# The last strip: three of POOL's subtractions given to VectorE, and seven matmuls on constants in TensorE's last two gaps

## The chip, the cores and the metric

The kernel runs on the eight cores of one Trainium2 chip. Each core works on four of the 32 images, with no exchange between cores. A core has five engines with queues of their own: TensorE (PE, matmuls into PSUM), VectorE (DVE), ScalarE (ACT), GpSimd (POOL) and SyncE (SP, which issues the DMAs here). Each queue is strictly in order; engines wait for each other through semaphores. The metric is the device time of the slowest core in microseconds (us), the median of several executions; lower is better.

## The reference

Input x has 32 images of 64 channels, 112 x 112, f32. Two layers, each with a residual:

```python
# layer 0: group norm, then a 3x3 convolution with weights sign(w) * alpha
x = x + _L0_conv_ref(_gn(x), L0_conv_weight, L0_conv_alpha)
# layer 1: group norm, then
x = x + _L1_conv_ref(_gn(x), L1_conv_w_in, L1_conv_w_dw, L1_conv_fft_filt, L1_conv_w_out)

def _L1_conv_ref(x, w_in, w_dw, fft_filt, w_out):
    h = jnp.einsum('oc,bchw->bohw', w_in, x)               # 64 -> 256 channels
    hp = h.reshape(b, c, hh // P, P, ww // P, P).transpose(0, 1, 2, 4, 3, 5)
    f = jnp.fft.rfft2(hp) * fft_filt                       # in patches of 8 x 8
    hp = jnp.fft.irfft2(f, s=(P, P))
    h = hp.transpose(0, 1, 2, 4, 3, 5).reshape(b, c, hh, ww)
    h = lax.conv_general_dilated(h, w_dw, (1, 1), 'SAME', feature_group_count=c, ...)   # depthwise 3x3
    x1, x2 = jnp.split(h, 2, axis=1)
    g = jax.nn.gelu(x1, approximate=False) * x2
    return jnp.einsum('oc,bchw->bohw', w_out, g)           # 128 -> 64 channels
```

## The kernel before, in words

A core handles its four images as two pairs; the 64 channels of the two images of a pair fill the 128 partitions. A pair is cut into 14 strips of 8 rows, and a strip into 7 blocks of 8 x 16 pixels (two patches each). Everything is one flat program of constants: each engine has its own list of steps, written out by hand in its own function, and the loop is a pipeline over steps t in which the strip at the front is transformed to the spectrum, the strip one step back (`MID`) is filtered and evaluated, the one two steps back (`UP`) is interpolated and gated, and the one three steps back (`OUT`) is projected and stored. So the order of work is nothing but the order of these hand-written lists plus the semaphores.

For a strip in its middle stage, and for each image of the pair, the 7 blocks are taken in four groups (`GROUPS`: groups 0, 1 and 2 have two blocks, group 3 has one). For each group there is this chain:

- TensorE: `evaluated`, f32 matmuls to the 121 nodes of a fast convolution (line 1125), into PSUM;
- VectorE: `weighted`, times the depthwise weights, PSUM to `v32` in SBUF (line 851), 1024 columns (512 for group 3). `v32` has three buffers that the groups share, so a weighting waits until the low half of the group that last had its buffer has been taken;
- ScalarE: `high_nodes`, `v32` rounded to f16 as `v_hi` (line 609);
- POOL: `low_nodes`, `v32` minus `v_hi`, as f16 in `v_lo` (line 502). It waits for the rounding.

The order of the groups is 3, 2, 1, 0 for image 0 and 3, 0, 1, 2 for image 1.

Then comes the upper stage. TensorE's `interpolated` (line 1144) multiplies `v_hi` and `v_lo` by the constants `c_ext`, 32 matmuls for one half of the 256 channels of one image: half 0 goes to the GELU, half 1 to the factor. VectorE's `carried0` (line 862) adds what the strip before left in two edge rows, ScalarE's `gelu` (line 623) takes the GELU, VectorE's `gated` adds the edge rows of half 1 (line 871) and multiplies (line 877), TensorE's `projected` (line 1160) applies `w_out` in f32, in two halves q of the width, and VectorE's `residual` (line 836) adds the result to X, which SP then stores.

Last come the steps behind the loop, which have nothing left to overlap with. The last strip is number 13 of the second pair (`LAST`). Its middle stage is the only step of the last pass of the loop; behind it VectorE has, in this order: residual 0 of strip 12, `carried0` of image 0 of strip 13, residual 1 of strip 12, `gated` of image 0, `carried0` of image 1, `gated` of image 1, and the two residuals of strip 13. TensorE has: projection 0 of strip 12, interpolation of image 0 half 0, projection 1 of strip 12 (which waits for residual 0 of strip 12), image 0 half 1 (which waits for the GELU of image 0, as it writes over the same PSUM), image 1 half 0, image 1 half 1 (which waits for the GELU of image 1), and both projections of strip 13. ScalarE has the two GELUs, behind the last roundings.

Of the kernel before, what the change touches and what calls it, by code (L numbers as in the profile page):

```python
# [8 lines left out]
ALU = mybir.AluOpType  # L9
# [83 lines left out]
def build(nc, x, conv_w, alpha, w_in, w_dw, filt, w_out, forward, pick, pair, apart, identity, nodes, taps, ext, out):  # L93
# [59 lines left out]
    with ctx:  # L153
# [74 lines left out]


        LAST = (PAIRS - 1, STRIPS - 1)  # L230
        Y_last = PS[:, BANK_P:BANK_P + YB, 0:EXT * YC].rearrange("p b (r c) -> p b r c", c=YC)
        Z_last = PS[:, BANK_P + YB, :]
        gel_last = hf[:].rearrange("p i k c -> p (i k c)")[:, 0:YB * WIN * YC].rearrange("p (b r c) -> p b r c", b=YB, c=YC)
# [52 lines left out]
        dve_conv = sem("dve_conv")  # L286
        dve_hf = sem("dve_hf")
        dve_v = [sem("dve_vA"), sem("dve_vB")]
        dve_c0 = sem("dve_c0")
        dve_c1 = sem("dve_c1")  # L290
        dve_y1 = sem("dve_y1")
# [18 lines left out]
        def folded(n, j):  # L310

            at = n * STRIPS + j
            if at < FIRST:
                return dma_fold[0], FOLD
            return dma_fold[at % 2], FOLD * (at // 2 + 1 - at % 2)

        def item(b, t, lag, prev, front):

# [150 lines left out]
        @block.gpsimd  # L469
        def _(pool):  # L470
            nc.gpsimd.memset(m_half[:], -0.5).then_inc(pool_zero, 1)
            for edge in (0, PITCH - 1):
                nc.gpsimd.memset(halves[:, :, :, :, edge:edge + 1], 0.0).then_inc(pool_zero, 1)
            pool.wait_ge(pool_zero, N_ZERO)

            def rstd_x(n):

                pool.wait_ge(dve_grpx, n * 4 + 3)
                nc.gpsimd.tensor_tensor(rstdx[n][:], vex[n][:], m_half[:], ALU.pow).then_inc(pool_rstdx, 1)

            def rstd_1(n):

                pool.wait_ge(dve_grp1, n * 4 + 3)
                nc.gpsimd.tensor_tensor(rstd1[:], ve1[:], m_half[:], ALU.pow).then_inc(pool_rstd1, 1)

            def low_strip(n, j):

                pool.wait_ge(act_shi, n * STRIPS + j + 1)
                nc.gpsimd.tensor_tensor(halves[:, j % 2, 1, :, 1:1 + W], n32[:, j % 2],  # L489
                                        halves[:, j % 2, 0, :, 1:1 + W], ALU.subtract).then_inc(pool_slo, 1)  # L490

            def spectrum_low(n, s):

                pool.wait_ge(act_xh, n * STRIPS + s + 1)
                nc.gpsimd.tensor_tensor(xf_halves[:, 1], xf[:], xf_halves[:, 0], ALU.subtract).then_inc(pool_xl, 1)  # L495

            def low_nodes(b, s, img, grp):

                k0, k1 = GROUPS[grp]
                at = V_ORDER[kind(b, s)][img].index(grp)  # L500
                pool.wait_ge(act_vhi[img], 4 * (b * STRIPS + s) + at + 1)
                nc.gpsimd.tensor_tensor(v_lo[:, img, :, k0:k1, :], v32[:, V_BUF[kind(b, s)][img][grp], :, 0:k1 - k0, :],  # L502
                                        v_hi[:, img, :, k0:k1, :], ALU.subtract).then_inc(pool_vlo[img], 1)

            def image(n, prev, front, more):

                for t in range(0 if n else 1, STRIPS if front else MID):
                    mid = item(n, t, MID, prev, front)
                    if more and CONV_FROM <= t <= CONV_TO:
                        for j in NORM_STEPS[t]:  # L510
                            low_strip(n + 1, j)
                        if mid:
                            for grp in V_ORDER["conv"][0]:
                                low_nodes(mid[0], mid[1], 0, grp)
                        if front:
                            spectrum_low(n, t)
                        if mid:
                            for grp in V_ORDER["conv"][1]:
                                low_nodes(mid[0], mid[1], 1, grp)
                    else:  # L520
                        if more and t == GROUP1_STEP:
                            rstd_1(n + 1)
                        if mid:
                            low_nodes(mid[0], mid[1], 0, 3)
                        if more and t == FILL_STEP:
                            low_strip(n + 1, EARLY)
                        if mid:
                            low_nodes(mid[0], mid[1], 0, 2)
                            low_nodes(mid[0], mid[1], 0, 1)
                        if front:  # L530
                            spectrum_low(n, t)
                        if mid:
                            low_nodes(mid[0], mid[1], 0, 0)
                            for grp in V_ORDER["plain"][1]:
                                low_nodes(mid[0], mid[1], 1, grp)

            rstd_x(0)
            for j in range(FIRST, STRIPS):
                low_strip(0, j)
            rstd_x(1)  # L540
            for j in range(len(EARLY_BANKS) - 1):
                low_strip(1, j)
            rstd_1(0)
            for j in range(len(EARLY_BANKS) - 1, FILL[0] + 1):
                low_strip(1, j)
            spectrum_low(0, 0)
            for j in range(FILL[0] + 1, EARLY):
                low_strip(1, j)
            for n in range(PAIRS + 1):
                image(n, n > 0, n < PAIRS, n + 1 < PAIRS)  # L550
# [200 lines left out]
        def _(dve):  # L751
# [95 lines left out]
            def weighted(b, s, img, grp, bank):  # L847
# [5 lines left out]
                    PS[:, bank:bank + 2, 0:(k1 - k0) * C2].rearrange("p i (k c) -> p i k c", c=C2),  # L853
                    smul[:].unsqueeze(1).unsqueeze(1).broadcast_to([128, 2, k1 - k0, C2]), ALU.mult).then_inc(dve_v[img], 1)

            def carried0(b, s, img):

                edge = y_of(b, s, img)[:, :, 0:2, :]
                if s:
                    dve.wait_ge(pe_y, 4 * (b * STRIPS + s) + 2 * img + 1)  # L860
                    dve.wait_ge(act_y0, y_free(b, s - 1, img))
                    nc.vector.tensor_tensor(edge, edge, carry[:, img, 0], ALU.add).then_inc(dve_c0, 1)
# [17 lines left out]
            def image(n, prev, front, more):  # L880

                for t in range(0 if n else 1, STRIPS if front else MID):
# [57 lines left out]
                    else:  # L940
# [39 lines left out]
                        if mid:  # L980
                            dve.wait_ge(pool_vlo[0], 4 * i + 2)
                            weighted(b, s, 1, 3, BANK_Q)
                        if more and t == FILL_STEP:
                            stats_1(n + 1, FILL[2])
                        if more and t == GROUP1_STEP:
# [4 lines left out]
                        if up:  # L990
                            gated(up[0], up[1], 1)
                        if mid:
                            dve.wait_ge(pool_vlo[0], 4 * i + 4)
                            weighted(b, s, 1, 1, BANK_Q)
                            dve.wait_ge(pool_vlo[1], 4 * i + 1)
                            weighted(b, s, 1, 2, BANK_P)

            def weights():

# [58 lines left out]
        def _(pe):  # L1058
# [70 lines left out]
            def interpolated(b, s, img, half, part=range(4)):  # L1129

                i = b * STRIPS + s
                opened = set()
                for at, grp in enumerate(V_ORDER[kind(b, s)][img]):
                    if half == 0:
                        pe.wait_ge(act_vhi[img], 4 * i + at + 1)
                        pe.wait_ge(pool_vlo[img], 4 * i + at + 1)
                    for patch in range(2 * GROUPS[grp][0], 2 * GROUPS[grp][1]):
                        for v in (v_hi, v_lo):
                            col = patch * P
                            while col < patch * P + EXT:  # L1140
                                b0 = col // YC
                                end = min(patch * P + EXT, (b0 + 1) * YC)
                                if at in part:
                                    last = nc.tensor.matmul(  # L1144
                                        y_of(b, s, img)[:, b0, :, col - b0 * YC:end - b0 * YC],
                                        v[:, img, patch % 2, patch // 2, half * HC:(half + 1) * HC],
                                        c_ext[:, :, col - patch * P:end - patch * P], start=b0 not in opened,
                                        stop=at == 3 and patch == 2 * GROUPS[grp][1] - 1 and v is v_lo, skip_group_check=True)
                                opened.add(b0)
                                col = end  # L1150
                if 3 in part:
                    last.then_inc(pe_y, 1)
# [220 lines left out]
            for n in range(PAIRS + 1):  # L1373
                image(n, n > 0, n < PAIRS, n + 1 < PAIRS)

            b, s = LAST
            i = b * STRIPS + s
            pe.wait_ge(dve_out, 2 * i - 2)
# [6 lines left out]
            interpolated(b, s, 0, 1)  # L1385
            pe.wait_ge(dve_v[1], 4 * i + 4)
            interpolated(b, s, 1, 0)
            pe.wait_ge(act_y0, y_free(b, s, 1))
            interpolated(b, s, 1, 1)
            pe.wait_ge(dve_out, 2 * i)  # L1390
            for q in range(2):
                projected(b, s, q)
# [29 lines left out]
```

## Time and profile before

| | before |
|---|---|
| time, median of 3 runs | 776.46 us (775.26 to 777.38) |
| span of the profiled execution (core 7, the slowest) | 773.5 us |
| spans of the eight cores | 769.8 to 773.5 us |
| TensorE busy | 683.7 us, 88% |
| VectorE busy | 590.6 us, 76% |
| POOL busy | 519.3 us, 67% |
| ScalarE busy | 440.8 us, 57% |

The profile is that of one execution; for this one only the span is known, from the first to the last instruction. Beside the runs' median it is 2.96 us shorter. Times in it are us from the span's start unless marked ns. PEclk is the clock granted to TensorE, as a share of its full 2.4 GHz.

### The profile page before, as it was taken

What the parts mean: (1) busy time and instruction counts of PE and PEld (TensorE: products, weight loads), DVE (VectorE), ACT (ScalarE), POOL (GpSimd) and SP (SyncE); (2) the same over time, 40 slices, a digit from 0 to 9 for tenths busy, and PEclk for the clock granted to TensorE, in tenths of its full rate; (3) what the DMA queues carried; (4) which work ended last, traced back from release to release, by engine and by line L of the source; (5) the groups of instructions that cost most, each with busy time, mean ns of one, the idle gap of its engine ahead of it and who ended that gap; (6) DMA issues with size and microseconds to landing.
All of it is one profiled execution on the core that took longest, in us unless ns stands there. A gap on an engine that the chain in (4) does not pass through costs nothing.

```text
span 773.5 us, 17504 instructions; the slowest of 8 cores (769.8 to 773.5 us)
## 1 busy us (share of the span) xinstructions
PE 683.7 (88%) x7164; PEld 437.3 (57%) x7164; DVE 590.6 (76%) x725; ACT 440.8 (57%) x552; POOL 519.3 (67%) x289
## 2 busy tenths in 40 slices
PE   0169999999999999998999999999999999999985
PEld 0036665565556565566566655665565655665553
DVE  4859757777777888867768887777778887787784
ACT  0146553567655655855646556666556656666552
POOL 0035444787777777967657778887777778887772
PEclk9999999999999999999999999999999999999998
DMA  9888543111111141123121111111111111111101
GB/s 273 256 230 214 130 105 85 31 26 46 48 48 38 41 140 49 38 74 84 26 59 48 39 49 25 52 47 48 49 41 40 41 50 25 50 49 48 50 25 51
DMA packets 26470, 55.49 MB, mean 72 GB/s; under 512 B 5046, under 2 KB 20248, under 8 KB 26392
## 3 DMA queue, kind: packets, MB, share of 16 engines
q1 hardware_dynamic: 26392, 54.38, 25.7%
q8 instruction: 58, 0.95, 0.5%
q14 instruction: 20, 0.16, 0.1%
HBM read 15.59 MB, written 12.85 MB: 37 GB/s over the span
## 4 chain that ended last, share of the span: by engine, by line
PE 33%; POOL 24%; DVE 19%; ACT 8%; DMA 8%; issue 7%; SPq 1%; DVEq 0%; POOLq 0%
POOL v_lo L502 17%; PE PS L1125 8%; PE PS L1087 7%; DVE v L851 7%; PE PS L1115 7%; PE PS L1144 7%; POOL xf_halves L495 6%; DMA S<-halves 4%; DVE g L877 3%; DVE X L836 3%; ACT v_hi L609 3%; DMA X<-in_x 3%; DVE hf L843 2%; POOL halves L489 2%; PE PS L1104 1%
## 5 line engine op out<-in xcount | busy, mean ns | idle before, releaser
L502 POOL TENSOR_TENSOR v_lo<-v,v_hi 128x512 f16<-128x512 f32 x224 | 418.2, 1891 | 149.7 <-ACT v_hi L609 149.7
L609 ACT ACTIVATE v_hi<-v 128x512 f16<-128x512 f32 x224 | 206.4, 944 | 172.4 <-DVE v L851 123.1
L851 DVE TENSOR_TENSOR v<-PS,smul 128x512 f32<-128x512 f32 x224 | 241.1, 1088 | 81.0 <-PE PS L1125 60.5
L1125 PE MATMUL PS<-hf,c_nodes 64*128 64x512 f32 (+1 forms) x896 | 213.3, 575 | 2.2 <-DVE v L851 2.2
L1144 PEld LDWEIGHTS PS<-c_ext,v_hi 128*128 128x128 f16 x1792 | 143.4, 97 | 87.5 <-ACT carry L629 39.9
L1144 PE MATMUL PS<-c_ext,v_hi 128*128 128x100 f16 (+2 forms) x1792 | 160.0, 203 | 24.8 <-ACT carry L629 20.7
L1144 PE MATMUL PS<-c_ext,v_lo 128*128 128x100 f16 (+2 forms) x1792 | 158.9, 202 | 0.0
L1144 PEld LDWEIGHTS PS<-c_ext,v_lo 128*128 128x128 f16 x1792 | 139.7, 97 | 0.3
L843 DVE TENSOR_TENSOR hf<-PS,mult 128x1024 f32<-128x1024 f32 (+1 forms) x112 | 119.4, 1087 | 9.2 <-PE PS L1115 8.5
L1087 PE MATMUL PS<-S,csign 128*64 128x448 f16 (+2 forms) x1068 | 101.5, 349 | 13.2 <-DMA S<-halves 11.7
L1115 PE MATMUL PS<-win_hi,xf_fold 128*128 128x256 f16 x392 | 90.5, 273 | 11.4 <-DVE hf L843 7.3
L1125 PEld LDWEIGHTS PS<-hf,c_nodes 64*128 64x128 f32 x896 | 72.0, 185 | 48.4 <-issue 18.3
L1087 PEld LDWEIGHTS PS<-S,csign 128*64 128x64 f16 x1068 | 65.4, 112 | 49.9 <-issue 14.9
L1115 PE MATMUL PS<-win_lo,xf_fold 128*128 128x256 f16 x392 | 90.2, 272 | 0.0
L489 POOL TENSOR_TENSOR halves<-n,halves 128x896 f16<-128x896 f32 x26 | 47.6, 1830 | 48.5 <-ACT halves L568 48.5
L877 DVE TENSOR_TENSOR g<-PS,gel 128x912 f32<-128x912 f32 (+2 forms) x55 | 60.8, 1106 | 8.6 <-PE PS L1144 1.5
L568 ACT ACTIVATE halves<-X,norm 128x896 f16<-128x896 f32 x28 | 31.5, 1129 | 55.2 <-DVE norm L779 28.3
L1160 PE MATMUL PS<-g,wout_sb 128*64 128x448 f32 (+2 forms) x224 | 56.8, 587 | 2.3 <-DVE g L877 1.9
L1104 PEld LDWEIGHTS PS<-c_fwd,xT 128*128 128x128 f32 x392 | 45.9, 191 | 21.4 <-ACT xT L585 19.3
L495 POOL TENSOR_TENSOR xf_halves<-xT,xf_halves 128x896 f16<-128x896 f32 x28 | 53.0, 1893 | 6.7 <-ACT xf_halves L599 6.7
L819 DVE SCALAR_TENSOR_TENSOR X<-PS,alpha_sb,X 128x896 f32<-128x896 f32 x28 | 32.2, 1150 | 32.2 <-PE PS L1087 32.0
L585 ACT ACTIVATE xT<-PS 128x896 f32<-128x896 f32 x28 | 25.7, 918 | 52.2 <-PE PS L1096 52.2
(58 smaller groups left out, 555.6 us busy)
## 6 DMA issues: line engine op xcount, KB each, us to landing
xf_fold<-xf_halves SPq DMA_DIRECT2D x112, 112.0 KB, 2.2
S<-halves SPq DMA_DIRECT2D x104, 114.0 KB, 2.3
X<-in_x SPq DMA_DIRECT2D x12, 896.0 KB, 10.0
out_x<-X SPq DMA_DIRECT2D x23, 448.0 KB, 2.6
X<-in_x SPq DMA_DIRECT2D x4, 448.0 KB, 14.7
out_x<-X SPq DMA_DIRECT2D x3, 392.0 KB, 2.5
out_x<-X SPq DMA_DIRECT2D x2, 504.0 KB, 2.7
S<-halves SPq DMA_DIRECT2D x4, 228.0 KB, 4.2
```

What stands on the lines that cost most here:

```text
L489: nc.gpsimd.tensor_tensor(halves[:, j % 2, 1, :, 1:1 + W], n32[:, j % 2], halves[:, j % 2, 0, :, 1:1 + W], ALU.subtract).then_inc(pool_slo, 1)
L495: nc.gpsimd.tensor_tensor(xf_halves[:, 1], xf[:], xf_halves[:, 0], ALU.subtract).then_inc(pool_xl, 1)
L502: nc.gpsimd.tensor_tensor(v_lo[:, img, :, k0:k1, :], v32[:, V_BUF[kind(b, s)][img][grp], :, 0:k1 - k0, :], v_hi[:, img, :, k0:k1, :], ALU. ...
L609: nc.scalar.activation(v_hi[:, img, :, k0:k1, :], v32[:, V_BUF[kind(b, s)][img][grp], :, 0:k1 - k0, :], ACT.Copy).then_inc(act_vhi[img], 1)
L843: nc.vector.tensor_tensor(hf[:, :, k0:k1, :], PS[:, bank:bank + 2, 0:(k1 - k0) * C2].rearrange("p i (k c) -> p i k c", c=C2), mult[:].unsq ...
L851: nc.vector.tensor_tensor(v32[:, V_BUF[kind(b, s)][img][grp], :, 0:k1 - k0, :], PS[:, bank:bank + 2, 0:(k1 - k0) * C2].rearrange("p i (k c ...
L877: nc.vector.tensor_tensor(g[:, img, r0:r1, :].rearrange("p r (b c) -> p b r c", c=YC), y_of(b, s, img)[:, :, r0:r1, :], gel_of(b, s, img)[ ...
L1087: last = nc.tensor.matmul(PS[r * C:(r + 1) * C, bank + h, i0 * W:(i0 + m) * W], csign[:, tap, :], S[:, r, row:row + m, 1 + dx:1 + dx + W], ...
L1115: last = nc.tensor.matmul(PS[:, bank + r, (k - k0) * C2:(k - k0 + 1) * C2], xf_fold[:, r, k, :], win[:], start=part == 0, stop=part == 1)
L1125: last = nc.tensor.matmul(PS[:, bank + side, 0:(k1 - k0) * C2], c_nodes[half, :], hf[half, img, k0:k1, :].rearrange("p k c -> p (k c)"), s ...
L1144: last = nc.tensor.matmul(y_of(b, s, img)[:, b0, :, col - b0 * YC:end - b0 * YC], v[:, img, patch % 2, patch // 2, half * HC:(half + 1) * HC],
L1160: last = nc.tensor.matmul(z_of(b, s, q)[img * C:(img + 1) * C, 0:(r1 - r0) * HALF_W], wout_sb[:], g[:, img, r0:r1, 1 + q * HALF_W:1 + (q + ...
```

## The change

Two things, both only in the last strip. First, three of its eight low-half subtractions (`LAST_SHARED`, as pairs of image and group: (0, 0), (1, 0), (1, 2)) are skipped in POOL's list and put into VectorE's, with a semaphore of their own, `dve_vlo`; TensorE and VectorE wait for that one where they waited for POOL's. Second, `kept_warm` runs f32 matmuls of a constant identity and the constant table `mult` (128x128 by 256 columns) into a PSUM bank that the last projection writes over later: four behind the interpolation of image 1 half 0, three behind image 1 half 1. Nothing reads their result.

```diff
+        LAST_SHARED = ((0, 0), (1, 0), (1, 2))
...
+        def low_nodes_done(b, s, img, grp):
+
+            at = V_ORDER[kind(b, s)][img].index(grp)
+            if shared(b, s, img, grp):
+                return dve_vlo, LAST_SHARED.index((img, grp)) + 1
+            before = sum(shared(b, s, img, other) for other in V_ORDER[kind(b, s)][img][:at])
+            return pool_vlo[img], 4 * (b * STRIPS + s) + at + 1 - before
...  POOL, low_nodes:
+                if shared(b, s, img, grp):
+                    return
...  VectorE:
+            def low_nodes(b, s, img, grp):
+
+                if not shared(b, s, img, grp):
+                    return
+                k0, k1 = GROUPS[grp]
+                at = V_ORDER[kind(b, s)][img].index(grp)
+                dve.wait_ge(act_vhi[img], 4 * (b * STRIPS + s) + at + 1)
+                nc.vector.tensor_tensor(v_lo[:, img, :, k0:k1, :], v32[:, V_BUF[kind(b, s)][img][grp], :, 0:k1 - k0, :],
+                                        v_hi[:, img, :, k0:k1, :], ALU.subtract).then_inc(dve_vlo, 1)
...
                             weighted(b, s, 1, 3, BANK_Q)
+                            low_nodes(b, s, 0, 0)
...
-                            dve.wait_ge(pool_vlo[0], 4 * i + 4)
+                            dve.wait_ge(*low_nodes_done(b, s, 0, 0))
                             weighted(b, s, 1, 1, BANK_Q)
+                            low_nodes(b, s, 1, 0)
                             dve.wait_ge(pool_vlo[1], 4 * i + 1)
                             weighted(b, s, 1, 2, BANK_P)
+                            low_nodes(b, s, 1, 2)
...  TensorE, interpolated:
-                        pe.wait_ge(pool_vlo[img], 4 * i + at + 1)
+                        pe.wait_ge(*low_nodes_done(b, s, img, grp))
...
+            def kept_warm(times):
+
+                for _ in range(times):
+                    nc.tensor.matmul(PS[:, BANK_P + YB, 0:C2], c_id[:, 0:HC], mult[:], start=True, stop=True)
...
             interpolated(b, s, 1, 0)
+            kept_warm(4)
             pe.wait_ge(act_y0, y_free(b, s, 1))
             interpolated(b, s, 1, 1)
+            kept_warm(3)
             pe.wait_ge(dve_out, 2 * i)
```

VectorE's queue in the last strip, before, from the weighting of group 3 of image 1 (`v32<-PS,smul`) to the carry addition of image 0 (`PS<-PS,carry`, the second one); `act_vhiA` and `act_vhiB` are the roundings of image 0 and 1:

```order
L851 TENSOR_TENSOR v32<-PS,smul 128x2x256 [waits pe_vB,pool_vloA]
L851 TENSOR_TENSOR v32<-PS,smul 128x1024 [waits pe_vB,pool_vloA]
L871 TENSOR_TENSOR PS<-PS,carry 128x3x76 [waits act_c1,pe_y]
L877 TENSOR_TENSOR g<-PS,gel 128x3x8x38 [waits dve_c1,pe_out,act_y0]
L851 TENSOR_TENSOR v32<-PS,smul 128x1024 [waits pe_vB,pool_vloA]
L851 TENSOR_TENSOR v32<-PS,smul 128x1024 [waits pe_vB,pool_vloB]
L836 TENSOR_TENSOR X<-PS,X 128x8x56 [waits pe_out]
L862 TENSOR_TENSOR PS<-PS,carry 128x3x76 [waits act_y0,pe_y]
```

The same stretch of VectorE's queue after the change (the lines have moved, line 867 is the weighting, 879 the new subtraction):

```order
L867 TENSOR_TENSOR v32<-PS,smul 128x2x256 [waits pe_vB,pool_vloA]
L879 TENSOR_TENSOR v_lo<-v32,v_hi 128x2x512 [waits act_vhiA]
L867 TENSOR_TENSOR v32<-PS,smul 128x1024 [waits pe_vB,pool_vloA]
L897 TENSOR_TENSOR PS<-PS,carry 128x3x76 [waits act_c1,pe_y]
L903 TENSOR_TENSOR g<-PS,gel 128x3x8x38 [waits dve_c1,pe_out,act_y0]
L867 TENSOR_TENSOR v32<-PS,smul 128x1024 [waits pe_vB,dve_vlo]
L879 TENSOR_TENSOR v_lo<-v32,v_hi 128x2x512 [waits act_vhiB]
L867 TENSOR_TENSOR v32<-PS,smul 128x1024 [waits pe_vB,pool_vloB]
L879 TENSOR_TENSOR v_lo<-v32,v_hi 128x2x512 [waits act_vhiB]
L852 TENSOR_TENSOR X<-PS,X 128x8x56 [waits pe_out]
L888 TENSOR_TENSOR PS<-PS,carry 128x3x76 [waits act_y0,pe_y]
```

Three subtractions stand in it now; two of them lie ahead of the residual of strip 12 and the carry addition of image 0, and the last one follows directly on the weighting of its own group.

TensorE's queue at the end, after the change, from the last matmuls of image 1's half 1 (line 1173) through the new ones (line 1408) to the last projections (line 1189):

```order
L1173 MATMUL PS<-c_ext,v_hi 128x10x10
L1173 MATMUL PS<-c_ext,v_lo 128x10x10
L1408 MATMUL PS<-mult,c_id 128x256 x3
L1189 MATMUL PS<-g,wout_sb 64x504 [waits dve_y1,dve_out]
L1189 MATMUL PS<-g,wout_sb 64x504
L1189 MATMUL PS<-g,wout_sb 64x504 [waits dve_y1]
L1189 MATMUL PS<-g,wout_sb 64x504
```

The three stand where the queue had nothing between the interpolation and the wait for the gate; the four stand in the same way ahead of the first matmul of image 1's half 1, which waits for the GELU.

## Rows read from the trace of the kernel before

**Rows 1.** The page: its first line, TensorE's busy time, its granted clock in slices.

```profile
span 773.5 us, 17504 instructions; the slowest of 8 cores (769.8 to 773.5 us)
...
PE 683.7 (88%) x7164; PEld 437.3 (57%) x7164; DVE 590.6 (76%) x725; ACT 440.8 (57%) x552; POOL 519.3 (67%) x289
...
PEclk9999999999999999999999999999999999999998
```

**Rows 2.** The chain of waits, core 7: start us, us, what.

```profile
757.57 1.46 PE PS L1144 x32
...
762.24 1.93 PE PS L1144 x32
```

**Rows 3.** Timeline of VectorE, core 7: start, us, operation, idle before.

```profile
748.65 0.69 DVE L851 TENSOR_TENSOR v<-PS,smul 128x512 f32<-128x512 f32 x1 [0.44 <-PE PS L1125]
750.10 1.22 DVE L851 TENSOR_TENSOR v<-PS,smul 128x1024 f32<-128x1024 f32 x1 [0.76 <-POOL v_lo L502]
751.60 0.40 DVE L871 TENSOR_TENSOR PS<-PS,carry 128x228 f32<-128x228 f32 x1 [0.28 <-PE PS L1144]
...
753.16 2.35 DVE L851 TENSOR_TENSOR v<-PS,smul 128x1024 f32<-128x1024 f32 x2
755.42 0.62 DVE L836 TENSOR_TENSOR X<-PS,X 128x448 f32<-128x448 f32 x1
755.95 0.40 DVE L862 TENSOR_TENSOR PS<-PS,carry 128x228 f32<-128x228 f32 x1
...
759.59 1.23 DVE L877 TENSOR_TENSOR g<-PS,gel 128x1026 f32<-128x1026 f32 x1
760.73 0.39 DVE L862 TENSOR_TENSOR PS<-PS,carry 128x228 f32<-128x228 f32 x1
764.19 0.40 DVE L871 TENSOR_TENSOR PS<-PS,carry 128x228 f32<-128x228 f32 x1 [3.07 <-PE PS L1144]
...
769.77 0.68 DVE L836 TENSOR_TENSOR X<-PS,X 128x504 f32<-128x504 f32 x1 [1.00 <-PE PS L1160]
```

**Rows 4.** Timeline of ScalarE, core 7.

```profile
754.41 2.19 ACT L609 ACTIVATE v_hi<-v 128x1024 f16<-128x1024 f32 x2 [0.77 <-DVE v L851]
756.50 1.01 ACT L623 ACTIVATE gel<-PS 128x1026 f32<-128x1026 f32 x1
```

**Rows 5.** Timeline of POOL, core 7.

```profile
752.36 7.44 POOL L502 TENSOR_TENSOR v_lo<-v,v_hi 128x512 f16<-128x512 f32 x4 [0.20 <-ACT v_hi L609]
```

**Rows 6.** Timeline of TensorE, core 7.

```profile
756.09 0.99 PE L1160 MATMUL PS<-g,wout_sb 128*64 128x448 f32 x4 [0.32 <-DVE X L836]
...
759.70 0.21 PE L1144 MATMUL PS<-c_ext,v_lo 128*128 128x100 f16 x1
759.95 0.20 PE L1144 MATMUL PS<-c_ext,v_hi 128*128 128x100 f16 x1
...
762.24 0.22 PE L1144 MATMUL PS<-c_ext,v_hi 128*128 128x100 f16 x1 [1.76 <-ACT hf L623]
...
766.10 3.63 PE L1160 MATMUL PS<-g,wout_sb 128*64 128x504 f32 x8 [1.95 <-DVE g L877]
```

**Rows 7.** Timeline of VectorE at the start of the kernel, core 7.

```profile
31.81 2.09 DVE L791 TENSOR_TENSOR halves<-n,halves 128x896 f16<-128x896 f32 x2
...
35.12 0.43 DVE L1004 TENSOR_TENSOR win_lo<-v,win_hi 128x256 f16<-128x256 f32 x1
```

**Rows 8.** Timeline of TensorE, an earlier strip, core 7.

```profile
723.27 1.80 PE L1104 MATMUL PS<-c_fwd,xT 128*128 128x128 f32 x14
```

**Rows 9.** Windows of 1 us, TensorE, core 7: busy, PEclk, DMA share, GB/s.

```profile
763.00:764.00 1.00, 1.00 (x18) 0.50 0.00 0
769.00:770.00 1.00, 0.73 (x2) 0.59 0.00 0
```

**Rows 10.** Windows of 1 us, TensorE, core 5.

```profile
766.00:767.00 1.00, 0.62 (x4) 0.96 0.00 0
```

**Rows 11.** Timeline of VectorE, core 3.

```profile
764.10 0.40 DVE L871 TENSOR_TENSOR PS<-PS,carry 128x228 f32<-128x228 f32 x1 [3.56 <-PE PS L1144]
```

More of the change, by code:

```diff
@@ L288, in build @@
         dve_v = [sem("dve_vA"), sem("dve_vB")]
+        dve_vlo = sem("dve_vlo")
         dve_c0 = sem("dve_c0")
@@ L315, in folded, with shared @@
             return dma_fold[at % 2], FOLD * (at // 2 + 1 - at % 2)
+        def shared(b, s, img, grp):
+            return (b, s) == LAST and (img, grp) in LAST_SHARED
+        def low_nodes_done(b, s, img, grp):
[4 more added lines that the diff above has]
+            return pool_vlo[img], 4 * (b * STRIPS + s) + at + 1 - before
         def item(b, t, lag, prev, front):
```

## The prediction

> **What bounds the kernel now.** I read the page first: TensorE is busy 88% of the span and its granted clock is full in every slice but the last [rows 1]. An edit confined to the last strip can't move that 88%; what it can move is the tail, so everything below is about the last 25 us. Its first line gives the eight cores: 769.8 to 773.5 us, so none is far from the slowest, which is the one profiled (core 7). Its span is 773.5 us; no device time of that one execution stands beside it, and the median of the three timed runs is 776.46, 2.96 above the span. I work out the change against the span and carry the difference over to the median.
>
> Next, the chain of waits. Near the end it is a single line handed from engine to engine: interpolation of image 0 (second half) from 757.57, interpolation of image 1 (second half) from 762.24, and behind them the last projections, from 766.10 [rows 2, 6]. Then the timelines of VectorE, ScalarE, POOL and TensorE, to see what stands ahead of each link [rows 3 to 6].
>
> Here is how the links before 757.57 hang together. VectorE does its last two weightings (groups 1 and 2 of image 1) back to back from 753.16, 2.35 us for the two, so their starts lie about 1.13 apart; then the residual at 755.42 and the carry addition of image 0 at 755.95, done at 756.35 [rows 3]. ScalarE rounds the two groups to f16 (754.41, 2.19 for two) and starts the GELU of image 0 at 756.50, right when its own roundings end; the GELU also needs that carry addition, which was ready 0.15 earlier [rows 4]. TensorE's interpolation waits for this GELU. POOL's last four subtractions end at 752.36 + 7.44 = 759.80 [rows 5].
>
> Is POOL on this path? Twice somebody waits for it in this stretch. VectorE's weighting at 750.10 stands 0.76 idle for it [rows 3]. And inside the interpolation of image 1, whose matmuls otherwise start 0.04 to 0.05 apart, TensorE pauses from 759.70 to 759.95: the next patches read the low half that POOL finishes at 759.80 [rows 5, 6]. Those 0.2 us are covered, though: the carry addition that follows on VectorE, at 760.73, starts 1.14 after the gating multiplication at 759.59, which is the spacing of two operations in a queue, so it came when VectorE was free and not when TensorE was [rows 3]. POOL holds nobody on the path; the VectorE queue carries every link.
>
> **The change part by part.**
>
> *Three subtractions leave POOL.* This could free the wait of 0.76 at 750.10, and doesn't: what VectorE waits for there is the subtraction of group 1 of image 0, which POOL keeps. POOL's last group then ends about 757.7 (it starts its copy of image 1's group 1 once ScalarE has rounded it, about 755.5, and takes a quarter of 7.44 or a bit more). The pause of 0.2 in the interpolation goes, but it was covered. Worth 0 us.
>
> *The same three enter VectorE's queue.* Nearest rows for the price: the same kind of operation, 896 wide with both inputs in SBUF, took 2.09 for two, and one 256 wide 0.43 [rows 7]. Two of 896 start 1.00 apart; the slope of (2.09 + 0.09)/2 = 1.09 against 0.43 is 0.66 per 640 columns, so 1024 columns cost 1.22 alone, and about 1.13 in a queue, the spacing that the weightings of 1024 show. POOL's own price for one is about 2.1. One by one:
>
> First, group 0 of image 0, after the weighting at 748.65: 749.25 to 750.4. VectorE idles there for 0.76 anyway; the next weighting slips from 750.10 to 750.4, and the carry addition behind it waits for TensorE until 751.60 as before. Cost 0.
>
> Second, group 0 of image 1, between the last two weightings. There is no idle time: 753.16 + 1.13 = 754.29 it starts, and the last weighting moves to 755.42. Cost 1.13.
>
> Third, group 2 of image 1, right behind that last weighting. It waits for ScalarE to round the very group just weighted. The weighting ends 755.42 + 1.22 = 756.64, the rounding (2.19/2 = 1.10) 757.77, and only then does the subtraction start, until about 758.95. VectorE is in order, so the residual and the carry addition stand behind it: the residual moves from 755.42 to 758.9, the carry addition from 755.95 to 759.43, done 759.83. Cost of the third: 1.1 waiting and 1.13 working, with the second some 3.45 to 3.5 in all.
>
> Who waits for these two? The GELU of image 0: 759.87 to 760.9 instead of 756.50 to 757.52, +3.37. And TensorE's projection of the strip before, from 756.09 to 759.57. TensorE has nothing else: it ended the interpolation ahead of it at 756.09 - 0.32 = 755.77, so an idle gap of 0.32 becomes one of 3.8 us [rows 6].
>
> *The clock of TensorE.* The tail of before shows what gaps do: after 1.76 idle before 762.24 the granted clock fell to 0.50, in full so from 763 to 764, that is from 2.4 to 1.2 GHz [rows 6, 9]. It cost: that interpolation took 1.93 instead of the 1.46 of the one before; the projections took 3.63, against 2 x 0.99 x 504/448 = 2.2 for two of the full-clock ones less 0.1 of overlap, say 2.07. So before pays 0.47 + 1.56 = 2.03 on core 7 [rows 2, 6]. Core 3, whose clock fell earlier, gives the price of an interpolation wholly at half clock: the carry addition behind it waited 3.56 instead of 3.07, so 1.93 + 0.49 = 2.42 [rows 3, 11].
>
> A gap of 3.8 us is twice the longest of these rows, 1.95, so I take it that the clock falls at or before the projection at 759.57. From there TensorE works with hardly a pause. How soon the clock is back, two rows bound: core 5 has 0.96 during 766 to 767, inside its last projections, while core 7 was still near half during 769 to 770, at the end of its 3.63 us of them [rows 9, 10]; some 3 to 4 us of work, then, and I estimate the return at 763.0 to 765.5. So the projection runs to about 761.2 (3.63/2 x 448/504 = 1.61 rather than 0.99), 0.3 past the GELU; the interpolation of image 0 761.2 to 763.6 (2.42); that of image 1 763.6 to 765.1 or 766.05, middle 765.5. The carry addition of image 1 then starts at 765.5, where before had 760.73: +4.8.
>
> *Seven matmuls on constants.* In order of the program they stand behind image 1's interpolation (four) and behind the last interpolation (three), each 128x128 by 256 columns of f32. Before has f32 matmuls of 128 columns: seven (14 records) in 1.80, so 0.25 each [rows 8]; 256 columns are 0.43 to 0.50, four 1.7 to 2.0, three 1.3 to 1.5; at half clock twice that. The first gap (carry addition, GELU and hand-overs) is 762.24 - 760.73 = 1.51 from the carry addition, so four end 0.1 to 0.5 after the GELU: cost 0.2. The second gap is 1.95: three fit, cost 0 at full clock, 0.6 to 1.0 at half. What they buy is that the last interpolation and projections run at full clock: back come the 2.03.
>
> *The sum.* Carry addition of image 1 at +4.8; with the four matmuls +5.0 at the last interpolation (767.3); it takes 1.46 instead of 1.93, +4.6; projections 2.07 instead of 3.63, +3.0; the last residual and store as before. So 773.5 + 3.0 = 776.5 for the span, and 776.46 + 3.0 = 779.5 for the median. Put together: +3.4 for VectorE's queue, +1.4 for the clock lost in the new gap, +0.2 for the matmuls, -2.0 for the clock kept.
>
> **A resource the trace doesn't show.** No two-input SBUF operation of VectorE runs beside POOL in this trace; the two rows of 896 are from 31.8 us, when POOL had nothing to do. The first added subtraction would lie beside POOL's own from 749.25 to about 750.1, where VectorE's wait for POOL's ends. From below it is 0; from above, if one stood still for the other, 0.8 us, of which 0.7 would reach the carry addition at 751.60 and all behind it. I take 0: the overlap is short, and the only rows for such an operation are those two. The Trainium skill (GPSIMD Engine Reference, Specifications) says that POOL shares its SBUF interfaces with VectorE and contends with VectorE instructions that have two SBUF inputs, which these three have; no run here shows it. By that rule the sum would be nearer 780.2.
>
> **The rivals.**
>
> Held clock: the gap of 3.8 us doesn't bring the clock down, or it is back at once. For it: projections and interpolations lie thick on either side. Against it: gaps half as long sufficed in the last 10 us. Then the GELU ends at 760.9, all +3.37 until the last interpolation, and -2.03 after: +1.3, 777.8.
>
> Subtraction and POOL in each other's way, as above: +3.7, 780.2.
>
> Half clock to the end: the four and three matmuls are then themselves on the path (+1.65 and +0.6), interpolations 2.42, projections 3.63: the last residual would end at about 779 instead of 769.77 + 0.68 = 770.45 [rows 3], +8.6, 785. Against it: TensorE has hardly any idle time after 759.57.
>
> Not slower: VectorE's three subtractions fit in its idle times (it has 0.44 and 0.76 ahead of two weightings, and 3.07 ahead of the carry addition at 764.19) and POOL's chain was the real pace. Then only the kept clock counts: 776.46 - 2.03 = 774.4. It is decided at the carry addition at 755.95: the GELU may start 2.03 later than 756.50 before the gain is used up, so the carry addition, 0.4 ahead of it, 758.1 at the latest. For it the third subtraction would have to be done without waiting for ScalarE's rounding, and the order of VectorE puts it ahead.
>
> **How the numbers follow.** Forecast 0.58 (its own range 778.6 to 780.4: the clock back sooner or later, and a slowest core that isn't always the same one), in each other's way 0.10, held clock 0.17, half clock to the end 0.04, not slower 0.11. About 0.3%, 2.3 us, is what can be told from no change. The forecast at +3.0 is above it by 0.7, so a seventh of it falls within. Slower: 0.50 + 0.10 + 0.04 = 0.64; same: 0.17 + 0.08 = 0.25; faster 0.11. The range, 777.0 to 781.2, takes in held clock and contention and leaves out the other two.
>
> **What would show it.** In the profile after: on VectorE a subtraction of about 1.2 us that starts some 1.1 us after the last weighting has ended, its idle time released by ScalarE's rounding; the GELU of image 0 some 3.4 us later against the weighting of group 1; TensorE idle for 3 to 4 us ahead of the second projection of the strip before, with the granted clock at 0.5 soon after and 1.00 in the last projections, these 2.1 us for both. Wrong would be the forecast if TensorE still waited nowhere for VectorE's third subtraction, if one of them took well over 1.3 us, or if the constants' matmuls ended after the last gate.

## The result, and the profile after

The changed kernel takes 780.73 us in the median of ten runs beside 776.46 before, measured in turn with it; the ratio is 1.0046 with a 95% interval of 1.0027 to 1.0064, so it is slower by 2.1 to 5.0 us. Two of its ten runs and one of before fell into a slower state of the chip (804.6 us and more); they are left out of the ratio, and the median of the other eight is 779.82 beside 776.46. The forecast was 779.5 us, within 777.0 to 781.2.

Spans by core scatter by several us from run to run, before the tail begins. The per-core view of the changed kernel shows it (core, span, mean granted clock):

```profile
core 0: 778.8 us, clock 0.993
core 1: 770.0 us, clock 0.998
core 2: 773.0 us, clock 0.997
core 3: 776.2 us, clock 0.996
```

In the profiled execution of before the cores lay within 3.7 us, here within 8.8, and core 0 reaches the last strip 1.6 us later than core 7 did there (its weighting of group 3 of image 1 starts at 750.24, not 748.65 as in [rows 3]). That part has nothing to do with an edit to the last strip. I therefore read all that follows from one stretch, on all eight cores: from the start of the weighting of image 1's group 3 in the last strip to the end of the last residual. I call it the tail; the rows for it are the first and the last of VectorE's timeline. On core 7 of before it is 769.77 + 0.68 - 748.65 = 21.80 [rows 3], here on core 0 774.26 + 0.68 - 750.24 = 24.70.

| tail, us, on cores 0 to 7 | | median |
|---|---|---|
| before | 21.26, 21.33, 21.34, 22.30, 21.33, 20.94, 21.33, 21.80 | 21.33 |
| changed | 24.70, 24.60, 24.80, 24.69, 24.67, 24.83, 24.72, 25.11 | 24.71 |

The tail is 3.38 us longer, inside the interval of the timed ratio. VectorE's timeline of the changed kernel, core 0 (start, us, line, operation, tiles; in brackets the idle time before it and what ended it; line 879 is the new subtraction, 867 the weighting, 852 the residual, 888 and 897 the carry additions, 903 the gate):

```profile
750.24 0.69 DVE L867 TENSOR_TENSOR v<-PS,smul 128x512 f32<-128x512 f32 x1 [0.44 <-PE PS L1154]
750.85 1.90 DVE L879 TENSOR_TENSOR v_lo<-v,v_hi 128x1024 f16<-128x1024 f32 x1
752.67 1.21 DVE L867 TENSOR_TENSOR v<-PS,smul 128x1024 f32<-128x1024 f32 x1
753.80 0.39 DVE L897 TENSOR_TENSOR PS<-PS,carry 128x228 f32<-128x228 f32 x1
...
755.35 1.22 DVE L867 TENSOR_TENSOR v<-PS,smul 128x1024 f32<-128x1024 f32 x1
756.48 1.22 DVE L879 TENSOR_TENSOR v_lo<-v,v_hi 128x1024 f16<-128x1024 f32 x1
757.61 1.22 DVE L867 TENSOR_TENSOR v<-PS,smul 128x1024 f32<-128x1024 f32 x1
759.95 1.22 DVE L879 TENSOR_TENSOR v_lo<-v,v_hi 128x1024 f16<-128x1024 f32 x1 [1.12 <-ACT v_hi L625]
761.10 0.62 DVE L852 TENSOR_TENSOR X<-PS,X 128x448 f32<-128x448 f32 x1
761.63 0.39 DVE L888 TENSOR_TENSOR PS<-PS,carry 128x228 f32<-128x228 f32 x1
...
767.37 0.39 DVE L888 TENSOR_TENSOR PS<-PS,carry 128x228 f32<-128x228 f32 x1
...
774.26 0.68 DVE L852 TENSOR_TENSOR X<-PS,X 128x504 f32<-128x504 f32 x1 [0.18 <-PE PS L1189]
```

Three things are to be seen. The second and third subtraction take 1.22 each, and VectorE stands idle 1.12 ahead of the third, until ScalarE has rounded the group: the carry addition of image 0 comes 11.39 after the tail's start, in before 755.95 - 748.65 = 7.30. The first subtraction takes 1.90, not 1.22. And the carry addition of strip 12 (line 897) now follows directly on the weighting, with no wait for TensorE: it stands at 3.56 instead of 2.95.

POOL's timeline on the same core has its own subtraction beside the first:

```profile
749.53 2.14 POOL L518 TENSOR_TENSOR v_lo<-v,v_hi 128x1024 f16<-128x1024 f32 x1 [1.08 <-ACT v_hi L625]
...
757.73 2.13 POOL L518 TENSOR_TENSOR v_lo<-v,v_hi 128x1024 f16<-128x1024 f32 x1 [2.62 <-ACT v_hi L625]
```

POOL needs 2.14 for it, as for its last one (2.13), beside which VectorE has no subtraction; it is VectorE that is held up. POOL's last one is over at 759.86, before VectorE's third begins.

TensorE on core 0: first the timeline (x8 are the records of four matmuls), then windows of 1 us (busy, granted clock, DMA).

```profile
761.77 1.34 PE L1189 MATMUL PS<-g,wout_sb 128*64 128x448 f32 x4 [3.82 <-DVE X L852]
...
766.83 1.96 PE L1408 MATMUL PS<-mult,c_id 128*128 128x256 f32 x8
...
770.16 1.53 PE L1408 MATMUL PS<-mult,c_id 128*128 128x256 f32 x6
772.27 1.95 PE L1189 MATMUL PS<-g,wout_sb 128*64 128x504 f32 x8 [0.58 <-DVE g L903]
```

```profile
762.00:763.00 1.00, 1.00 (x4) 0.63 0.00 0
763.00:764.00 1.00, 0.97 (x15) 0.50 0.00 0
764.00:765.00 1.00, 1.00 (x17) 0.50 0.37 151
765.00:766.00 1.00, 1.00 (x19) 0.67 0.76 308
766.00:767.00 1.00, 1.00 (x27) 1.00 0.00 0
```

The gap ahead of the second projection is 3.82 us, on all eight cores. On core 0 the clock then falls to 0.50 and is back within 765 to 766. The last projections take 1.95 instead of 3.63 [rows 6]. The chain of waits shows where the half clock stood on the path and where the full one did (start, us, what):

```profile
763.14 2.53 PE PS L1173 x32
...
768.88 1.46 PE PS L1173 x32
```

The first is the interpolation of image 0 at half clock (1.46 in [rows 2]), the second the last one, which had been 1.93.

### The profile page after: what moved, and what is told of

Same layout as the page of the kernel before. It is cut to its first block, busy times and chain, and to the rows that moved or that the text cites. A ratio compares the mean times of both kernels' runs of the same rounds, so it can differ in the third digit from the quotient of the medians.

```text
span 778.8 us, 17532 instructions; the slowest of 8 cores (770.0 to 778.8 us)
## 1 busy us (share of the span) xinstructions
PE 688.7 (88%) x7178; PEld 440.0 (57%) x7178; DVE 594.6 (76%) x728; ACT 441.0 (57%) x552; POOL 513.2 (66%) x286
## 4 chain that ended last, share of the span: by engine, by line
PE 37%; POOL 23%; DVE 19%; ACT 7%; issue 6%; DMA 6%; SPq 1%; DVEq 0%; POOLq 0%
POOL v_lo L518 17%; PE PS L1116 11%; PE PS L1154 8%; PE PS L1144 7%; PE PS L1173 7%; DVE v L867 7%; POOL xf_halves L509 5%; DVE X L852 3%; DVE g L903 3%; ACT v_hi L625 3%; DMA X<-in_x 2%; DMA S<-halves 2%; DVE hf L859 2%; PE PS L1133 1%; DMA xf_fold<-xf_halves 1%
## 5 line engine op out<-in xcount | busy, mean ns | idle before, releaser
L518 POOL TENSOR_TENSOR v_lo<-v,v_hi 128x512 f16<-128x512 f32 (+1 forms) x221 | 412.0, 1891 | 155.2 <-ACT v_hi L625 155.2
L1173 PE MATMUL PS<-c_ext,v_hi 128*128 128x100 f16 (+2 forms) x1792 | 161.7, 204 | 22.6 <-ACT carry L645 20.7
L639 ACT ACTIVATE gel<-PS 128x912 f32<-128x912 f32 (+2 forms) x55 | 50.1, 911 | 10.4 <-DVE PS L888 10.4
```

The source lines that it names most:

```text
L1173: last = nc.tensor.matmul(y_of(b, s, img)[:, b0, :, col - b0 * YC:end - b0 * YC], v[:, img, patch % 2, patch // 2, half * HC:(half + 1) * HC],
```

## The experiments

All tails are measured as above, on eight cores. The matmuls alone, the subtractions alone and the last version were also timed in five rounds against the kernel before. The others were run once; a single time says nothing at this scatter, so their tails carry the argument.

**The matmuls alone.** The kernel before plus:

```diff
             interpolated(b, s, 1, 0)
+            kept_warm(4)
...
             interpolated(b, s, 1, 1)
+            kept_warm(3)
```

> Tail means: from the start of the weighting of image 1's group 3 in the last strip to the end of the last residual, on each core (before: 20.9 to 22.3 us, median 21.3; after: 24.7 to 25.1). Only the seven matmuls, the subtractions stay on POOL. Theory (the matmuls keep the clock at 2.4 GHz through the last interpolation and the projections, and lie in the gaps): tail 19.8 on every core, the clock 1.00 to the end, time 1.5 to 2 us less than before. Rival (the clock falls all the same, or the matmuls stand in the way): clock 0.50 in the projections, tail 21.3 or more.

Tail 19.64 or 19.65 on every core, the time 774.63 us, ratio 0.9973 (0.9953 to 0.9992): faster than both kernels. VectorE's timeline and a window of TensorE's clock, core 2:

```profile
770.60 0.68 DVE L836 TENSOR_TENSOR X<-PS,X 128x504 f32<-128x504 f32 x1 [1.27 <-PE PS L1160]
771.46 0.68 DVE L836 TENSOR_TENSOR X<-PS,X 128x504 f32<-128x504 f32 x1 [0.18 <-PE PS L1160]
```

```profile
770.00:772.00 2.00, 1.42 (x8) 1.00 0.00 0
```

The wait for the last projection is 0.18 instead of 1.00 [rows 3] and the clock 1.00 to the end. The scatter of 20.94 to 22.30 between the cores is gone too: it was the clock, which fell at different moments. The median core gains 1.69.

**The subtractions alone.** The changed kernel without both `kept_warm` lines.

> Only the three subtractions move to VectorE, no matmuls are added. Theory (the subtractions cost 4.0 at image 0's GELU, of which 0.6 is the slow first one, and the clock another 1.1 ahead of it and some 1.5 to 2 at the end): tail 26.2 to 26.7, time 4.5 to 5.5 us more than before. Rival (the extra matmuls are what costs): tail as before, 21.3, or little more.

Tail 25.47 to 26.24, median 25.70; time 781.68 us, ratio 1.0072 (1.0047 to 1.0098). The direction is the theory's and so is the time, 5.3 more than the 776.41 of before in these rounds, but the median tail lies 0.5 below the range that it gave. The carry addition of image 1 comes at 16.9 to 18.0, in the changed kernel at 17.0 to 17.5. On six cores the clock falls again in the last projections, but too late to cost a full 1.7. On cores 4 and 5 it came back late from the new gap (carry addition at 17.9) and then stayed at 1.00 to the end without any added matmul. Core 2, windows of 2 us:

```profile
770.00:772.00 2.00, 0.24 (x7) 0.93 0.00 0
772.00:774.00 2.00, 1.81 (x6) 0.50 0.00 0
774.00:776.00 2.00, 1.54 (x6) 0.72 0.00 0
```

On that core the projections took 3.35, between the 1.95 and the 3.63 of the other two states. So the matmuls are worth 1.0 beside the subtractions (25.70 against 24.71), 1.7 without them.

**The new gap filled.** The changed kernel plus:

```diff
             interpolated(b, s, 0, 0)
+            pe.wait_ge(dve_v[1], 4 * i + 3)
+            kept_warm(7)
             pe.wait_ge(dve_out, 2 * i - 1)
             projected(b, s - 1, 1)
```

> The changed kernel with seven more such matmuls in the gap of 3.8 us ahead of the second projection of strip 12. Theory (the clock falls because of this gap, and that costs 1.1 us): clock 1.00 throughout, tail 23.6 instead of 24.7 on each core. Rival (the clock isn't what is lost between image 0's GELU and the carry addition of image 1, it is the order of the queues alone): tail 24.7.

Tail 23.61 or 23.62 on every core. TensorE's timeline and window, core 1:

```profile
759.99 3.25 PE L1408 MATMUL PS<-mult,c_id 128*128 128x256 f32 x14
763.97 0.99 PE L1189 MATMUL PS<-g,wout_sb 128*64 128x448 f32 x4 [0.73 <-DVE X L852]
```

```profile
762.00:765.00 3.00, 2.23 (x10) 1.00 0.00 0
```

So 1.10 of the changed kernel's tail is the clock that its own gap took down. The rest, 23.61 against 19.64, is 3.97, and the carry addition of image 0 stands at 11.37 to 11.38 against 7.30, with the GELU bound by it instead of by ScalarE: the queue of VectorE and nothing more.

**The first subtraction one place later.** The changed kernel with:

```diff
                             weighted(b, s, 1, 3, BANK_Q)
-                            low_nodes(b, s, 0, 0)
...
                             weighted(b, s, 1, 0, BANK_P)
+                            low_nodes(b, s, 0, 0)
```

> The changed kernel with VectorE's first subtraction one place later, behind the weighting that waits for POOL, where POOL has nothing to do. Theory (it took 1.90 instead of 1.22 because POOL's own subtraction ran beside it): 1.22 now, tail within 0.2 of 24.7, since it now stands ahead of the carry addition of strip 12. Rival (the first one of a kind is slow, or its inputs are fresh): 1.9 again, and the tail longer by 0.8.

VectorE, core 6:

```profile
752.76 1.22 DVE L867 TENSOR_TENSOR v<-PS,smul 128x1024 f32<-128x1024 f32 x1 [0.76 <-POOL v_lo L518]
753.90 1.22 DVE L879 TENSOR_TENSOR v_lo<-v,v_hi 128x1024 f16<-128x1024 f32 x1
```

It takes 1.22 on all eight cores. The weighting ahead of it waits for POOL's subtraction to end, so here POOL has nothing to do, and the operation is still the first of its kind. Its inputs have lain longer, though, and ScalarE has other work beside it. Two ScalarE rows settle both points: the first is of the changed kernel, core 0, the second of the run below in which the third subtraction stands later, core 2.

```profile
758.86 1.06 ACT L625 ACTIVATE v_hi<-v 128x1024 f16<-128x1024 f32 x1 [1.21 <-DVE v L867]
```

```profile
761.91 1.01 ACT L639 ACTIVATE gel<-PS 128x1026 f32<-128x1026 f32 x1
```

The third subtraction of the changed kernel starts at 759.95, 0.03 after its rounding ended, and takes 1.22: fresh inputs cost nothing. The third one of the other run, from 762.03, lies beside ScalarE's GELU, as the slow one does, and takes 1.23: the GELU costs nothing either. The tail is 24.76 to 24.87 on six cores, as expected, and 25.29 and 25.62 on the other two, where the clock was back later. The slow first subtraction is thus a matter of POOL's own running beside it.

**The third back on POOL.** The changed kernel with `LAST_SHARED = ((0, 0), (1, 0))`.

> Tail as before: from the start of the weighting of image 1's group 3 in the last strip to the end of the last residual (before 21.3, changed kernel 24.7, matmuls alone 19.64). The changed kernel with the third subtraction (image 1, group 2) back on POOL. Theory (of the 3.98 us at image 0's GELU the third costs 1.12 of waiting and 1.13 of work, the second 1.13, the first 0.6): residual 1 place later by only 1.73 against before, GELU of image 0 too, tail 21.4, if the clock holds (gap 2.1 instead of 3.8), up to 22.4 if it doesn't. Rival (POOL's end is what sets the pace once VectorE is relieved of it): image 1's interpolation waits for POOL, tail above 22.4 at full clock.

Tail 21.36 to 21.39 on six cores, 22.53 and 22.58 on cores 3 and 1, where the clock fell. The third costs 2.36 at the carry addition of image 0 (9.02 instead of 11.38) and the clock on top. Core 0, the start of the tail and that carry addition:

```profile
744.14 0.69 DVE L867 TENSOR_TENSOR v<-PS,smul 128x512 f32<-128x512 f32 x1 [0.45 <-PE PS L1154]
...
753.16 0.39 DVE L888 TENSOR_TENSOR PS<-PS,carry 128x228 f32<-128x228 f32 x1
```

POOL's longer list shows nowhere in the tail.

**The third kept on VectorE, but later.** The changed kernel with:

```diff
                             weighted(b, s, 1, 2, BANK_P)
-                            low_nodes(b, s, 1, 2)
...
             residual(b, s - 1, 0)
             carried0(b, s, 0)
+            low_nodes(b, s, 1, 2)
```

> The changed kernel with VectorE's third subtraction moved behind the residual and the carry addition of image 0, everything else kept. Theory (it costs because these two stand behind it, not because VectorE does it): residual at 8.5 instead of 10.85 after the reference weighting, tail 21.4 if the clock holds, up to 22.4 if it doesn't, with the subtraction beside the GELU. Rival (VectorE's load itself is the cost): tail 23.5 or more.

VectorE, core 2:

```profile
759.70 1.22 DVE L867 TENSOR_TENSOR v<-PS,smul 128x1024 f32<-128x1024 f32 x1
760.83 0.61 DVE L852 TENSOR_TENSOR X<-PS,X 128x448 f32<-128x448 f32 x1
761.36 0.39 DVE L888 TENSOR_TENSOR PS<-PS,carry 128x228 f32<-128x228 f32 x1
762.03 1.23 DVE L879 TENSOR_TENSOR v_lo<-v,v_hi 128x1024 f16<-128x1024 f32 x1 [0.28 <-ACT v_hi L625]
```

Tail 21.37 or 21.38 on seven cores and 22.55 on one. The same subtraction on the same engine costs nothing behind the carry addition and 2.36 plus the clock ahead of it. This is the plainest of the runs: it is the place in the queue that costs, not the load.

**The first back on POOL.** The changed kernel with `LAST_SHARED = ((1, 0), (1, 2))`.

> The changed kernel with the first subtraction (image 0, group 0) back on POOL. Theory (it costs 0.6 by running beside POOL's own, nothing else): carry addition of strip 12 at 2.95 as before instead of 3.56, tail 24.1. Rival (POOL's chain with one more in it ends too late and gives the 0.6 back as a wait): tail 24.7.

Both carry additions came 0.6 earlier on every core (2.95 and 10.79 instead of 3.56 and 11.38), as the theory had it. VectorE, core 2:

```profile
750.79 1.22 DVE L867 TENSOR_TENSOR v<-PS,smul 128x1024 f32<-128x1024 f32 x1 [0.75 <-POOL v_lo L518]
752.29 0.40 DVE L897 TENSOR_TENSOR PS<-PS,carry 128x228 f32<-128x228 f32 x1 [0.28 <-PE PS L1173]
```

The tail didn't follow: 23.86, 23.87, 24.11 and 24.13 on four cores, but 24.48 to 24.96 on the other four. The carry addition of image 1 came 6.1 to 6.5 after image 0's on those four, 5.5 to 5.8 on the others. On core 0, one of the four, the half clock lay over more of the interpolations, from within 756 to 758 until within 762 to 764; on core 3, one with 23.87, it was back about 3 us sooner, counted from the tail's start. Core 0:

```profile
756.00:758.00 2.00, 0.74 (x2) 0.62 0.00 0
758.00:760.00 2.00, 2.00 (x19) 0.50 0.00 0
760.00:762.00 2.00, 2.00 (x29) 0.50 0.56 229
762.00:764.00 2.00, 2.00 (x29) 0.68 0.00 0
```

So 0.6 is what the first subtraction costs in the queue, and how much of it reaches the end depends on the clock.

**Four matmuls alone.** The kernel before with `kept_warm(4)` and without the three.

> The kernel before with only the four matmuls in the first gap, none in the second. Theory (the clock falls in the tail only when both gaps come close behind each other; with the first one filled it holds until the last projection has begun): tail 19.6 on most cores, 20.5 at most on some. Rival (each gap alone brings the clock down): projections at 0.50, tail 21.2.

Neither: 19.64 or 19.65 on cores 0, 3 and 6, 20.22 to 20.92 on four, 21.30 on core 2, as long as before. Each theory holds on some cores. Core 0 and core 2:

```profile
764.00:766.00 2.00, 1.66 (x8) 1.00 0.00 0
```

```profile
762.00:764.00 2.00, 1.56 (x4) 0.63 0.00 0
```

With the gap of 1.95 alone left of the two, the clock falls on five cores and not on three in one and the same execution. With the three matmuls in it the tail was 19.64 or 19.65 on all eight.

**A version drawn from these.** One subtraction on VectorE, where it idles, and the links between the two GELUs closer (`interpolated` has `part`, a range of the four groups, as its last argument):

```diff
-        LAST_SHARED = ((0, 0), (1, 0), (1, 2))
+        LAST_SHARED = ((1, 2),)
...  VectorE, in the loop
                             weighted(b, s, 1, 2, BANK_P)
-                            low_nodes(b, s, 1, 2)
...  VectorE, behind the loop
             residual(b, s - 1, 1)
+            low_nodes(b, s, 1, 2)
+            carried0(b, s, 1)
             gated(b, s, 0)
-            carried0(b, s, 1)
...  TensorE, interpolated
-                    if half == 0:
+                    if half == 0 and at in part:
...  TensorE, behind the loop
+            pe.wait_ge(dve_v[1], 4 * i + 4)
+            interpolated(b, s, 1, 0, range(0, 2))
             pe.wait_ge(dve_out, 2 * i - 1)
             projected(b, s - 1, 1)
             pe.wait_ge(act_y0, y_free(b, s, 0))
             interpolated(b, s, 0, 1)
-            pe.wait_ge(dve_v[1], 4 * i + 4)
-            interpolated(b, s, 1, 0)
-            kept_warm(4)
+            interpolated(b, s, 1, 0, range(2, 4))
+            kept_warm(3)
```

> A version drawn from the runs so far: one subtraction alone goes to VectorE (image 1, group 2), behind the second residual of strip 12, where VectorE waits for TensorE anyway; the carry addition of image 1 stands ahead of image 0's gate; TensorE does the first two groups of image 1's half 0 before the second projection of strip 12; three matmuls on constants in the first gap and three in the second. Theory (the last link between the two interpolations and the GELU of image 1 is VectorE's gate, 0.8 us, and POOL's end comes next): carry addition of image 1 at 11.3 instead of 12.1 after the reference weighting, tail 18.8 to 19.0 (matmuls alone 19.64, before 21.3), the clock 1.00 to the end, time 2 to 3 us less than before. Rival (POOL's or ScalarE's end holds the interpolation of image 1, or the shorter gaps bring nothing): tail 19.6.

Tail 18.72 or 18.73 on every core, 2.6 below before and 0.9 below the matmuls alone. Four things were changed at once, and what each is worth is not shown. VectorE, core 7:

```profile
760.63 1.22 DVE L879 TENSOR_TENSOR v_lo<-v,v_hi 128x1024 f16<-128x1024 f32 x1
762.60 0.40 DVE L888 TENSOR_TENSOR PS<-PS,carry 128x228 f32<-128x228 f32 x1 [0.76 <-PE PS L1173]
```

The timed ratio, 0.9977 (0.9951 to 1.0004), neither confirms nor denies it: 2.6 of 776 us is 0.34%, inside the interval, and so is no gain at all. The tail is shorter on every core; that the whole kernel is faster than before isn't settled by these rounds, and still less that it beats the matmuls alone (0.9953 to 0.9992).

## Why the prediction was right, and where terms of it missed

The sign, the time and the main mechanism came out: VectorE's queue sets image 0's GELU, and the clock falls in the gap that this opens. The median of all ten runs, 780.73, lies in the stated range, but above the narrower one of the forecast itself (778.6 to 780.4); the 779.82 of the eight in the ratio lies in both. Term by term, each in us of the tail:

| term of the sum | forecast | measured | by what |
|---|---|---|---|
| VectorE's queue, at image 0's GELU | +3.4 | +3.97 | gap filled against matmuls alone |
| clock lost in the new gap | +1.4 | +1.10 | changed kernel against gap filled |
| the seven matmuls on the path | +0.2 | 0 | core 0: four end at 768.79, the GELU at 768.83 |
| clock kept at the end | -2.0 | -1.69 | matmuls alone against before, median core |
| sum | +3.0 | +3.38 | |

The measured terms are of consecutive runs and add up to the sum exactly; that isn't a check but how they are formed. The checks are the runs that undo one thing. The split hangs on the order, too: taken the other way round, the subtractions cost 4.37 (25.70 against 21.33), not 4.8, and the matmuls beside them gave back 0.99, not 2.0. That the sum came within 0.4 is in part luck: the queue was put 0.6 too low, and the clock of the new gap and the matmuls on the path 0.5 too high.

POOL worth nothing off the path: right. With the third subtraction back on POOL the carry additions came no later than with it on VectorE in a better place (both 9.02), and nobody waited for it.

The first subtraction, "Cost 0": this step missed, and with it came one of the prediction's own signs of being wrong, a subtraction of well over 1.3. It took 1.90, ended 1.08 after POOL's own had ended at 751.67 and pushed the carry addition of strip 12 by 0.61. It lay beside POOL for 0.82 and got hardly anywhere in that time: 1.90 - 1.22 = 0.68 were lost. The upper bound of the paragraph on contention, 0.8 of which 0.7 on the path, was the right end, and I chose the other for want of a row. What the Trainium skill says (GPSIMD Engine Reference, Specifications), that VectorE instructions with two SBUF inputs contend with POOL, was borne out. The tail's +3.38 lies between the forecast's +3.0 and the +3.7 of that rival, which had a chance of 0.10 and the right mechanism for this term. The queue term is the forecast's 3.37 and these 0.6.

The second, 1.13, and the third, 1.1 of waiting and 1.13 of work: right, with 1.13 between the starts, 1.12 idle and 1.15 to the residual. The two rivals that hung on the clock fell: it didn't hold through the gap, on any of the eight cores, and it didn't stay down to the end. I had put its return at 763.0 to 765.5, which is 4.1 to 6.6 after the residual at 758.9; on core 0 it was back about 4.6 after the residual at 761.10, and by the windows of the other cores 3.8 to 5.7 after theirs. Its price of 1.4 was 0.3 too high.

"Clock kept, -2.0" was taken from core 7 alone, which lost more than most: 21.80 against a median of 21.33. The slowest core sets the time, but which core is slowest is decided long before the tail; the median core was the better price.

The matmuls cost nothing on five cores and 0.07 on cores 2, 5 and 7: eight records in 1.96, 0.49 a matmul as the upper estimate had it, but I had counted their gap from the carry addition on, and TensorE begins them before that: on core 0 the gap is from 766.83 to 768.88, 2.05 us. On cores 1 and 6 TensorE even idled 0.16 after them.

Not slower, the rival with 0.11, would have needed the third subtraction in another place. The kernel with it there had the tail of before, 21.37: the clock won paid for the first and second subtraction.

## What to carry to other kernels

In an in-order queue an operation costs by what stands behind it: ask, for each operation moved into a queue, when its input is ready and who waits for its successors. The third subtraction cost 2.4 us and a fall of the clock ahead of two small operations, and nothing behind them. And read an idle time of a receiving engine as room only if the operation's input is there when the idle time begins, and no partner engine works on the same memory beside it.

Filling a short gap of TensorE ahead of work on the critical path with matmuls on constants was worth 1.7 us here on its own; test such an edit apart from the others, as a loss in the same change can hide it.

## What the runs showed of the hardware that was not expected

A subtraction of VectorE with both inputs in SBUF (f32 minus f16, 128x1024) takes 1.22 alone and 1.88 to 1.90 when it starts 0.8 before a like one of POOL ends; POOL's own is not lengthened (2.14). Of the 0.8 beside POOL it loses nearly all, 0.66 to 0.68.

The clock fell in before's tail on all eight cores with idle gaps of 1.76 and 1.95, at moments that differed by core; with the first of them filled, on five of eight; with both filled, on none; with both filled and a gap of 3.82 ahead of them, on all eight. With the third subtraction on POOL or later that gap was 1.47, and the clock fell on two and on one of eight. On core 0 of the changed kernel it was at 0.50 from 762.3 to 765.7, while TensorE was busy all the time.
